# Attention scores computed two heads at a time in the two halves of TensorE's rows

## The diff under test

Heads are laid out so that neighbouring heads lie in the two halves of the rows (even ones on rows 0 up, odd ones on rows 64 up). A step now takes two banks of a ring, one for each half, and issues its matmuls alternately for the two halves. The causal masks are no longer added by an identity of 128 rows: identity and mask are cut along the contraction into parts of 64 rows (layer 0, two parts) or 32 rows (layer 1, four parts), held in both halves, and each bank gets one accumulating matmul per part, which covers all diagonal blocks of the bank at once. The reductions and exponentials are as many as before and of the same size; they are taken in pairs, and weights in the order of steps (`PACE`) are doubled for the paired steps. Exponentials of a group of four heads come as five pairs, three before and two after the steps between.

```diff
--- before.py
+++ after.py
@@ -62,23 +62,40 @@
         eng.wait_ge(self.taken, row * self.per_row + self.uses.index(use) + 2)
 
 
-def max_units(heads):
+def max_pairs(heads):
 
     out = []
     for i, n in ((3, 1), (2, 1), (1, 2), (0, 4)):
-        out += [(i, h, n) for h in range(0, heads, n)]
+        out += [(i, j, n) for j in range(0, heads // 2, n)]
     return out
 
 
+def score_pieces(q, side):
+
+    if q == 4:
+        return [(0, side, 2), (256, 2 + side, 2)]
+    c = 2 * (q // 2) + side
+    return [(0, c, 0)] if q % 2 == 0 else [(0, c, 1), (384, c, 3)]
+
+
+def score_place(c, kb):
+
+    for q in range(5):
+        for side in range(2):
+            for c0, head, block in score_pieces(q, side):
+                if (head, block) == (c, kb):
+                    return 2 * q + side, c0
+
+
 
 
 PACE = ({"norm": 50, "xnT": 14, "qk": 20, "router": 20, "weights": 15, "unit": 32, "down": 9, "split": 5,
-         "stacks": 1.5, "v": 9, "max": 6, "max_split": 1.4, "max_rows": 10, "rwkv_proj": 46.8, "max_load": 5,
-         "exp": 9, "values": 30, "turn": 10, "attnT": 15, "oproj": 60, "hT": 45, "ffn": 15, "ffn_down": 9,
+         "stacks": 1.5, "v": 9, "max": 12, "max_split": 1.4, "max_rows": 10, "rwkv_proj": 46.8, "max_load": 5,
+         "exp": 18, "values": 30, "turn": 10, "attnT": 15, "oproj": 60, "hT": 45, "ffn": 15, "ffn_down": 9,
          "ffn_tok": 40, "s": 2.7, "end": 20, "maxima": 10, "experts_tok": 1},
         {"norm": 50, "xnT": 21, "qk": 20, "router": 20, "rank": 30, "weights": 15, "unit": 32, "down": 9,
-         "split": 15.8, "stacks": 5, "v": 9, "max": 12, "max_split": 4, "max_rows": 20, "max_load": 5,
-         "exp": 4.2, "values": 30, "turn": 10, "attnT": 7.5, "s": 13.5, "end": 20, "maxima": 20,
+         "split": 15.8, "stacks": 5, "v": 9, "max": 24, "max_split": 4, "max_rows": 20, "max_load": 5,
+         "exp": 8.4, "values": 30, "turn": 10, "attnT": 7.5, "s": 13.5, "end": 20, "maxima": 20,
          "experts_tok": 1.4})
 
...
@@ -176,9 +193,9 @@
         "xnT": ["xnT"], "qk": ["q", "k"], "router": ["router"], "rank": ["rank"],
         "weights": ["weights"] + [("weight", e) for e in range(LEAD[layer])],
         "unit": [("gate", *n), ("up", *n)] + ([("weight", *n)] if n and n[0] >= LEAD[layer] else []),
-        "v": ["v"], "max": [("max", *n)], "max_rows": ["max_rows"],
+        "v": ["v"], "max": [("max", *n, side) for side in range(2)], "max_rows": ["max_rows"],
         "rwkv_proj": ["rk", "rv", "rr"], "experts_tok": ["experts_tok"],
-        "exp": [("exp", *n)], "turn": [("turn", *n)], "attnT": ["attnT"], "oproj": ["oproj"], "hT": ["hT"],
+        "exp": [("exp", *n, side) for side in range(2)], "turn": [("turn", *n)], "attnT": ["attnT"], "oproj": ["oproj"], "hT": ["hT"],
         "ffn": [("gate", *n), ("up", *n)], "ffn_tok": ["ffn_tok"], "s": ["s"],
     }.get(name, [])
@@ -192,6 +209,7 @@
     J = H // 2
     G = H // 4
     ROWS = H * D
+    SPAN = (64, 32)[layer]
     E = a[("ew1", "gate_w")[layer]].shape[0]
     FF = a["w1"].shape[1]
     NF = FF // P
@@ -208,8 +226,9 @@
 
         ident = sb("ident", [P, P])
         identb = sb("identb", [P, P], BF16)
-        future_key = sb("future_key", [P, P], BF16)
-        past_query = sb("past_query", [P, P], BF16)
+        future_key = sb("future_key", [P, P // SPAN, P], BF16)
+        past_query = sb("past_query", [P, P // SPAN, P], BF16)
+        ident_rows = sb("ident_rows", [P, P // SPAN, P], BF16)
         earlier = sb("earlier", [P, P], BF16)
         onesb = sb("onesb", [P, P], BF16)
...
@@ -486,7 +510,7 @@
                     sp.wait_ge(max_stored, row * 16 + 16)
                     for half in range(2):
                         p0 = 64 * half + COPIES * D
-                        src = max_dram.rearrange("(s h) t -> s h t", s=PARTS)[:, half * J:(half + 1) * J, :]
+                        src = max_dram.rearrange("(s j two) t -> two s j t", s=PARTS, two=2)[half, :, 0:J, :]
                         sp.dma_start(Q[p0:p0 + PARTS], src).then_inc(max_loaded, 16)
 
@@ -600,22 +624,37 @@
                     pe.matmul(SUM.tile[:], we_down[:, e, :], hidden_e[:, e % 2, :], start=(e == 0), stop=last)\
                         .then_inc(SUM.full if last else hidden_e_used, 1)
 
-                def max_unit(n):
+                def masks(slots_of, mask, columns, count):
+
+                    for part in range(P // SPAN):
+                        for side in range(2):
+                            p0 = 64 * side
+                            rhs = mask[p0:p0 + SPAN, part:part + 1, :]
+                            if count > 1:
+                                rhs = rhs.to_broadcast([SPAN, count, P])
+                            mm = pe.matmul(columns(slots_of[side].tile), ident_rows[p0:p0 + SPAN, part, :], rhs,
+                                           start=False, stop=part == P // SPAN - 1, skip_group_check=True)
+                            if part == P // SPAN - 1:
+                                mm.then_inc(slots_of[side].full, 1)
+
+                def max_pair(n):
 
                     if n == 0:
                         pe.wait_ge(stacks_loaded, row * 16 * STACK_DMAS + 16 * STACK_DMAS)
-                    i, h0, count = max_units(H)[n]
-                    slot = front[("max", n)]
-                    slot.claim(pe, row, ("max", n))
-                    keys = (i + 1) * P
+                    i, j0, count = max_pairs(H)[n]
+                    pair = [front[("max", n, side)] for side in range(2)]
+                    for side in range(2):
+                        pair[side].claim(pe, row, ("max", n, side))
+                    keys, wide = (i + 1) * P, T // count
                     for c in range(count):
-                        p0, j, c0 = 64 * ((h0 + c) // J), (h0 + c) % J, c * (T // count)
-                        q = Q[p0:p0 + COPIES * D, j, i * P:(i + 1) * P]
-                        k = K[p0:p0 + COPIES * D, j, 0:keys]
-                        pe.matmul(slot.tile[:, c0:c0 + keys], q, k, start=True, stop=False)
-                        mm = pe.matmul(slot.tile[:, c0 + i * P:c0 + keys], identb[:], future_key[:],
-                                       start=False, stop=True)
-                    mm.then_inc(slot.full, 1)
+                        for side in range(2):
+                            p0 = 64 * side
+                            q = Q[p0:p0 + COPIES * D, j0 + c, i * P:(i + 1) * P]
+                            k = K[p0:p0 + COPIES * D, j0 + c, 0:keys]
+                            pe.matmul(pair[side].tile[:, c * wide:c * wide + keys], q, k,
+                                      start=c == 0, stop=False, skip_group_check=True)
+                    masks(pair, future_key,
+                          lambda tile: tile[:].rearrange("p (c k) -> p c k", c=count)[:, :, i * P:keys], count)
 
                 def max_rows():
                     pe.wait_ge(max_parts_ready, row + 1)
@@ -630,40 +669,35 @@
                     SUM.drawn(pe, row, "sum")
                     transpose_blocks("experts_tok", lambda i: expertsT[:, i * P:(i + 1) * P])
 
-                def scores(g, u):
-
-
-                    def piece(dst, h, kb):
-                        p0, j = 64 * (h // J), h % J
-                        rows = COPIES * D + PARTS
-                        pe.matmul(dst, K[p0:p0 + rows, j, kb * P:(kb + 1) * P], Q[p0:p0 + rows, j, kb * P:T],
-                                  start=True, stop=False)
-                        return pe.matmul(dst[:, 0:P], identb[:], past_query[:], start=False, stop=True)
-
-                    if (g, u) == (0, 0):
+                def scores(g, q):
+
+                    if (g, q) == (0, 0):
                         pe.wait_ge(max_loaded, row * 32 + 32)
-                    slot = back[("exp", g, u)]
-                    slot.claim(pe, row, ("exp", g, u))
-                    if u < 8 and u % 2 == 0:
-                        mm = piece(slot.tile[:], 4 * g + u // 2, 0)
-                    elif u < 8:
-                        piece(slot.tile[:, 0:384], 4 * g + u // 2, 1)
-                        mm = piece(slot.tile[:, 384:512], 4 * g + u // 2, 3)
-                    else:
-                        for c in range(2):
-                            mm = piece(slot.tile[:, 256 * c:256 * c + 256], 4 * g + 2 * (u - 8) + c, 2)
-                    mm.then_inc(slot.full, 1)
+                    pair = [back[("exp", g, q, side)] for side in range(2)]
+                    for side in range(2):
+                        pair[side].claim(pe, row, ("exp", g, q, side))
+                    count = len(score_pieces(q, 0))
+                    for n in range(count):
+                        for side in range(2):
+                            c0, c, kb = score_pieces(q, side)[n]
+                            p0, j = 64 * side, 2 * g + c // 2
+                            rows = COPIES * D + PARTS
+                            pe.matmul(pair[side].tile[:, c0:c0 + T - kb * P], K[p0:p0 + rows, j, kb * P:(kb + 1) * P],
```

(70 more changed lines are left out.)

## The program it belongs to

```python
# layer 0, H = 16, hd = 8
scores = jnp.einsum('bqhd,bkhd->bhqk', q, k) / np.sqrt(hd)
scores = jnp.where(causal, scores, jnp.finfo(scores.dtype).min)
attn = jax.nn.softmax(scores, axis=-1)
o = jnp.einsum('bhqk,bkhd->bqhd', attn, v)
# layer 1, H = 8, 3 dimensions
scores = jnp.einsum('bhtd,bhsd->bhts', q3, k3) * scale + q_on_dir[..., :, None] * k_on_dir[..., None, :]
scores = jnp.where(causal, scores, -jnp.inf)
attn = jax.nn.softmax(scores, axis=-1)
out = jnp.einsum('bhts,bhsd->bhtd', attn, v)
# besides: experts (8 in layer 0, 16 in layer 1, two for each token), a dense FFN and a recurrence in layer 0
```

## The kernel as it stood

| | before |
|---|---|
| median of 3 runs | 4098.8 us |
| span of the profiled execution | 4092.1 us, 45950 instructions |
| TensorE (PE) busy | 3735.8 us, 91% |
| VectorE (DVE) busy | 2250.6 us, 55% |
| ScalarE (ACT) busy | 1267.1 us, 31% |
| mean granted TensorE clock | 0.812 |
| maxima: scores L615, masks L616 | x1536 each, mean 381 and 258 ns |
| exponentials: scores L639, masks L641 | x1536 each, mean 340 and 245 ns |
| row maxima on VectorE, L1070 | x1056, 663.6 us, mean 641 ns |
| exponentials on ScalarE, L831 | x960, 553.6 us, mean 596 ns |

### Its profile

One profiled execution on the slowest core, in us unless ns is written; L12 is line 12 of the kernel. 1 busy time (PEld: TensorE's weight loads), 2 busy tenths in 40 slices (PEclk: granted clock), 3 DMA queues, 4 the chain that ended last, 5 costly groups with the idle time before them and its releaser, 6 DMA issues. The chain is left out here.

```text
span 4092.1 us, 45950 instructions
## 1 busy us (share of the span) xinstructions
PE 3735.8 (91%) x14788; PEld 1474.5 (36%) x14788; DVE 2250.6 (55%) x4419; ACT 1267.1 (31%) x2405; POOL 264.2 (6%) x308
## 2 busy tenths in 40 slices
PE   6899899899899898898898985999999999999999
PEld 2333333333333333333333332333333333333333
DVE  5555565555555555555555635555555555555553
ACT  0422431431431432332342341233333333333332
POOL 0110110110110110110110000000000000000000
PEclk7767877867767768777786877999999999999998
DMA  2000000000000000000000002000000000000000
GB/s 65 30 15 18 32 14 18 32 14 18 32 14 18 32 14 24 26 14 24 26 19 20 24 7 53 15 14 15 17 14 14 14 14 16 14 14 14 14 14 13
DMA packets 85796, 83.93 MB, mean 21 GB/s; under 512 B 6636, under 2 KB 79004, under 8 KB 82428
## 3 DMA queue, kind: packets, MB, share of 16 engines
q1 hardware_dynamic: 64724, 71.20, 5.6%
q10 hardware_dynamic: 20968, 11.70, 1.0%
HBM read 57.19 MB, written 25.69 MB: 20 GB/s over the span
## 5 line engine op out<-in xcount | busy, mean ns | idle before, releaser
L1070 DVE TENSOR_REDUCE row_max<-front 128x1 f32<-128x512 f32 (+3 forms) x1056 | 663.6, 641 | 304.6 <-PE front L616 267.0
L615 PE MATMUL front<-k_stack,q_stack 48*128 48x256 bf16 (+7 forms) x1536 | 584.8, 381 | 124.2 <-DMA k_stack<-qk_scratch 121.5
L831 ACT ACTIVATE probs<-back 128x512 f32<-128x512 f32 x960 | 553.6, 596 | 399.2 <-PE back L641 362.1
L639 PE MATMUL back<-q_stack,k_stack 51*128 51x512 bf16 (+7 forms) x1536 | 522.4, 340 | 22.7 <-DVE x_out L1189 13.2
L539 PE MATMUL front<-xnT,we_gate 128*128 128x512 f32 x768 | 478.2, 709 | 0.0
L539 PE MATMUL front<-xnT,we_up 128*128 128x512 f32 x768 | 455.4, 679 | 13.4 <-DVE gated_e L1046 9.4
L600 PE MATMUL experts_sum<-hidden_e,we_down 128*128 128x512 f32 x768 | 456.8, 679 | 4.6 <-DVE hidden_e L1062 4.6
L616 PE MATMUL front<-future_key,identb 128*128 128x128 bf16 x1536 | 396.1, 258 | 0.0
L1046 DVE SCALAR_TENSOR_TENSOR gated_e<-gated_e,front 128x512 f32<-128x512 f32 x192 | 131.5, 685 | 458.9 <-ACT gated_e L778 458.3
L641 PE MATMUL back<-past_query,identb 128*128 128x128 bf16 x1536 | 377.1, 245 | 0.0
L1050 DVE SCALAR_TENSOR_TENSOR gated_e<-gated_e,front 128x512 f32<-128x512 f32 x384 | 264.0, 687 | 186.0 <-PE front L539 138.8
(11 more groups left out here) (176 smaller groups left out, 3231.5 us busy)
## 6 DMA issues: line engine op xcount, KB each, us to landing
qk_scratch<-parts SPq DMA_DIRECT2D x32, 384.0 KB, 2.9
q_stack<-qk_scratch SPq DMA_DIRECT2D x32, 192.0 KB
k_stack<-qk_scratch SPq DMA_DIRECT2D x32, 192.0 KB
x_in<-in_x SPq DMA_DIRECT2D x16, 256.0 KB, 18.8
q_stack<-qk_scratch SPq DMA_DIRECT2D x32, 128.0 KB
k_stack<-qk_scratch SPq DMA_DIRECT2D x32, 128.0 KB
x_res<-in_x SPq DMA_DIRECT2D x16, 256.0 KB, 3.5
between<-x_out ACTq DMA_DIRECT2D x16, 256.0 KB, 3.9
```

The source lines that it names most:

```text
L615: pe.matmul(slot.tile[:, c0:c0 + keys], q, k, start=True, stop=False)
L639: pe.matmul(dst, K[p0:p0 + rows, j, kb * P:(kb + 1) * P], Q[p0:p0 + rows, j, kb * P:T], start=True, stop=False)
L831: act.activation(probs[:, g % 2, u, :], slot.tile[:], ACT.Exp).then_inc(slot.taken, 1)
L1070: dve.tensor_reduce(row_max[:, i, h0:h0 + heads], src[:, :, 0:(i + 1) * P], AX.X, ALU.max)\
```

## Expected

TensorE, 91% busy, was taken to bound the kernel. Per batch row, 38 us less plus 4 us for the clock, minus 4 us given back, times 16 rows is 608 us, so 3490 us, between 3320 and 3690 us.

## On the chip

Faster: a run takes 8.7% less time than it did.

| | before | after |
|---|---|---|
| median | 4094.4 us (4 runs) | 3736.5 us (4 runs, 3728.7 to 3738.5) |
| profiled execution | 4092.1 us | 3733.8 us |
| layer 0 / layer 1 in it | 2485.6 / 1606.5 us | 2180.0 / 1553.8 us |
| TensorE busy / not busy | 3735.8 / 356 us | 2951.2 / 783 us |

The ratio is 0.9129, with a 95% interval from 0.9098 to 0.9159. Layer 1 is counted from its first matmul.

What follows compares the result with a forecast made beforehand.

Steps and rivals of the forecast that it cites:

- The price of a change between row sizes: On TensorE, each change between 24 or 48 rows and 128 rows costs about 0.11 us; 384 changes per batch row, 41 us.
- alternating between the halves costs nothing: On TensorE, two matmuls in different halves of the rows, into different banks, start together and run side by side.
- The rival: Each alternation between halves also drains TensorE, 110 us instead of 77 per row, about 4620 us; chance of slower 0.05.
- TensorE's saving: Scores and masks, both layers: 38 us less per batch row from fewer changes and columns, plus 4 us for layer 0's clock.
- the sum: TensorE's changes and columns per batch row: 41 and 36 us before, at most 13 and 26 us afterwards.
- What is given back: Stalls where pairs stand next to each other, and perhaps weight loads of the short masks: 4 us per batch row.
- room to follow: VectorE, 42% busy in the maxima stretch, and ScalarE, 51% in the exponentials', can both follow a shorter stretch, with stalls.
- the columns of the parts: Layer 1's masks in four parts: counted within its 26,600 column times per batch row, of 63,500 in both layers.

## Review

### Why the prediction was wrong

The kernel became faster, as forecast, but by 358 us instead of 604 (from 4094.4 to 3490), which left it at 3736 us, outside the range of 3320 to 3690 us. The main cause of the gain is that TensorE, which bounded the kernel, no longer changes between 24 or 48 rows and 128 rows around every mask, and computes two heads at once: its busy time fell by 784.6 us, from 3735.8 to 2951.2. The main cause of the shortfall is that a step claims two banks of a ring of three before it starts, so TensorE and the engine that empties the banks take turns: TensorE's time without work rose by 426.3 us, from 356.3 to 782.6. 784.6 less 426.3 is the 358.3 us between the two profiled executions.

- **The price of a change between row sizes, 0.11 us, and that alternating between the halves costs nothing: right.** In the changed kernel two scores of 512 columns take 0.23 us together and eight mask parts 0.31 us with the change that follows. The rival, that each alternation drains TensorE and the time becomes 4620 us, did not happen. The page "TensorEngine Tiling (Array Packing)" of the Trainium skill says the same under "Key Properties": changing the tiling mode drains TensorE, changing the tile does not. The traces agree, and add the price: 0.11 us. With both banks of a step computed in one half of the rows, banks claimed singly, nothing overlapping, the kernel (which leaves out the heads of the other half) took 3821.7 us, 273 us less than before: fewer changes alone pay for more columns.
- **TensorE's saving, 42 us per batch row or 672 us: right, and a little low.** It measured 785 us. Layer 0's granted clock rose from 0.75 to 0.80, where the sum had taken the clock as it was: matmuls that the change doesn't touch became faster too (the 256 of `hT` by `w` took 173.2 us instead of 210.7). And layer 0 has only about 47 changes per batch row by the trace, where the sum had allowed two for each of its 42 steps: steps that follow each other directly need none.
- **What is given back, 4 us per batch row: this is the step that failed.** It measured 426 us over 16 rows, 27 us per row. 201 us are waits for VectorE's row maxima (none before) and 139 us for ScalarE's exponentials (4 before); the rest is mainly VectorE's reading of expert banks in the same ring (38 us), the load of the maxima (30 us; with the maxima stored so that this wait was gone, the time was the same, 3735.3 us) and two small waits for ScalarE. The prediction read VectorE's 42% of busy time in the maxima stretch of a row and ScalarE's 51% in the exponentials' as room to follow. That share says how much work there is, not whether two engines can work at the same time. In the changed kernel's maxima stretch TensorE and VectorE are each busy 28 us out of 41, in good part by turns: a pair takes 1.6 to 1.7 us, of which 0.8 us are TensorE's, and then VectorE's first 0.64 us reduction frees the bank that TensorE still lacks.
- **That the turns are the cause, and not VectorE's rate alone:** with one bank claimed at a time and the same reductions and exponentials, those waits fell from 201 to 21 us and from 139 to 23 us, and the kernel took 3629.8 us. With pairs kept but four banks in the maxima's ring, the maxima stretch of a row in layer 0, from the first reduction to the last, went from 39.5 to 30.7 us with the same reductions. With readers that read a quarter of the columns (this leaves out most of the softmax), the waits were still 111 and 73 us and the kernel took 3539.2 us: the mean wait for a maximum fell by 0.37 us, just as much as one reduction did. Under "PSUM Bottleneck" the same page of the Trainium skill warns that tiling speeds up TensorE but not the emptying of PSUM; the traces agree with the warning, and the number of banks, and how many a step claims at once, decided how much of it was felt.
- **Layer 1's gain, 53 us, was small for a second reason.** Its masks come in four parts of 32 rows. With one 128-row mask per bank, pairs kept, layer 1 took 1464.9 us instead of 1553.8, 89 us less. The prediction had the columns of the parts in its sum, and these come to 55 of the 89 us; the other 34 us are not columns, and their cause stays open. It did not see that the masks could keep their 128 rows at two changes per step, as many as with parts.

Part of the gap stays open: claiming singly returns 107 us of the 247 us between forecast and result, since TensorE then overlaps less (its busy time rose by 221 us). With layer 0 claiming singly and layer 1 in pairs with 128-row masks the kernel took 3528.0 us, which returns 208 of the 247 us, but with masks that the forecast was not made for. How much of the 426 us could be had with both, overlap and a fourth bank for both rings, was not tried: the kernel uses eight banks, and where one ring got a fourth, the other gave it (3797.4 us).

### What to carry to other kernels

When a change makes the producer emit two banks at a time, look at the ring before the engines' busy shares: with three banks and claims of two, producer and reader took turns here, and each pair cost the producer's time plus one read. Where the masks keep the row size of the scores, claim each bank just before its own first matmul: matmuls for the other half of the rows still overlap when both banks are free, and here that was worth 107 us, all of it in layer 0. Where a 128-row mask stands between the halves it is a loss: with such masks one bank at a time took 3753.0 us, pairs 3636.7 us.
